# Re-spacing the side work of a software-pipelined attention pass on one Trainium2 core

## The chip, the cores and the metric

The kernel runs on one core of a Trainium2 chip. Its engines are TensorE (PE; its weight loads are PEld), VectorE (DVE), ScalarE (ACT), GpSimd (POOL) and SyncE (SP, which only issues DMAs here). Each runs its own instruction stream in order and waits on semaphores. The metric is the device time in microseconds, median of three runs.

## The reference

Two residual blocks on x (8 x 512 x 512, float32). First cross-attention with a context of 8 x 1601 x 512 and 16 heads of 32, whose query and output projections are int8-quantised; then a mixture of eight experts, two for each token.

```python
x = x + _L0_xattn_ref(_layernorm(x), ctx_2048, ...)
#   q = _qdq(x) @ _qdq(wq).T + bq;  k, v = split(cond @ wkv.T + bkv)
#   attn = softmax(q k^T / sqrt(32));  o = attn v;  out = _qdq(o) @ _qdq(wp).T + bp
x = x + _L0_ffn_ref(_layernorm(x), w_gate, wi_0, wi_1, wo)
#   top 2 of 8 experts, silu(x wi_0) * (x wi_1) @ wo, weighted by softmax
```

## The kernel before

**Slots.** `attention_pass` is one long software pipeline. Its clock is the *slot*: one pair of key tiles (two of 128 keys) against one head's 512 queries. A head has 7 slots, a *unit* (four heads) has `SLOTS` = 28, a batch has four units, so 112 slots; with eight batches the main part has 896 slots (`LAST`), and 48 slots of prologue and of epilogue stand around it. Below, "slot 88" means slot 88 of a batch's 112, and unit 0 is slots 0 to 27, unit 1 28 to 55, unit 2 56 to 83, unit 3 84 to 111.

**The core work of a slot s.** PE makes the scores of s (L493); ACT takes their exponentials (L642); DVE subtracts the high half to get the low half (`low_probabilities`, L764, both inputs in SBUF); PE multiplies the probabilities of slot s-3 with the values (L604, `LAG` = 3). There are two score buffers and four probability buffers. Scores of s wait for the exponentials of s-2.

**Key and value projections of the next unit.** PE spreads them over the 28 slots of the unit before (L510, L526), in eight jobs k0 v0 k1 v1 k2 v2 k3 v3. Each job ends in a copy of its high part on ACT and its low part on DVE (L770, L779), which frees the job's PSUM bank. There are three banks (`BANKS`). The keys then go through 12 DMAs of SP (`stack_keys`, L422) into `k_stack`, one set of 12 for ranges 0 to 2, one for range 3. The first waits stand at a unit's first slot, the second set is waited for by the scores of a unit's sixth slot (`LATE_GROUP`, so slots 5, 33, 61 and 89).

**Side work.** For the batch before: `normalise` (9 POOL instructions for a unit: L905, L909, L912), maximum, rounding (DVE L861), conversion to integers (`ints`, ACT L721), transposes (`turn`), the output projection (`project`, PE L545), its scaling (`y`, DVE L865), the residual (`x2`, POOL L956), statistics (DVE L870), the norm (POOL), and the normed rows for the expert stage (`centre`, `high` on ACT, `low` on DVE L883, `xn_turn` and `gate` on PE L558 and L568, `logits` on DVE L889). For the batch after: the norm of x, `q_round` (DVE L838), `q_ints` (ACT L700), `q_turn`, `q_project` (PE L586), `q_u` (DVE L844), `q_high` (ACT L714), `q_low` (DVE L849); and the context, 16 pieces, each loaded by SP into one of four buffers (L431), converted by ACT (L678), and its low part made by POOL (`context_low`, L402). SP loads piece n after POOL is done with piece n-4.

**The plan.** `Plan.__init__` writes for every slot which side work stands in it; each engine's loop then emits, slot by slot, the core instruction and after it what the plan has there. The order on an engine is fixed by this; nothing is timed, an instruction that waits holds all behind it on its engine. SP's loop has no core work to pace it: it runs ahead until a semaphore holds it. A side job on PE takes a bank when the plan's `free_from` says that one is free; at run time it waits (`begin`) for the instruction that frees the bank's last occupant. `FOLLOWS` gives the distance in slots from a PE job to what follows it.

Of the kernel before, what the change touches and what calls it, by code (L numbers as in the profile page):

```python
# [20 lines left out]
CC = C // P  # L21
QT = N // P
# [197 lines left out]
def steps_of(job):  # L220
# [5 lines left out]

OUT_SLOTS = dict(load=-6, bias=-2, round=0, ints=3, turn=6, stats=22)
OUT_SLOTS_END = dict(load=0, bias=4, round=0, ints=1, turn=2, stats=8)
NORM_SLOTS = dict(centre=0, high=1, low=2, xn_turn=7, xn_store=6)
NORM_SLOTS_END = dict(centre=0, high=1, low=2, xn_turn=3, xn_store=3)  # L230
QUANT_SLOTS = dict(q_round=0, q_ints=3, q_turn=6)
QUANT_SLOTS_FIRST = dict(q_round=0, q_ints=1, q_turn=2)
FOLLOWS = {
    "gate": dict(logits=1), "project": dict(y=1, x2=2, x2_store=8), "turn": dict(turned=1, project=4),
    "xn_turn": dict(xn_copy=1, gate=4), "q_turn": dict(q_turned=1), "q_project": dict(q_u=1, q_high=4, q_low=5, q_store=8),
}
# [7 lines left out]
class Plan:  # L244


    def __init__(self):
        self.table = {}
        for b in range(B):
            at = (NBLK * (b - 1)) * SLOTS if b else FIRST  # L250
            main = b > 0
            self.put("q_load", b, 0, at)
            self.put("q_aggregate", b, 0, at + (14 if main else 12))
            self.put("q_norm", b, 0, at + (15 if main else 12))
            self.put("q_scales", b, 0, at + (34 if main else 18))
            self.put("sx_store", b, 0, at + (36 if main else 18))
            self.put("sx_load", b, 0, at + (43 if main else 19))
            for m in range(QT):
                self.put("q_stats", b, m, at + (6 + 2 * m if main else 8 + m))
                self.put("q_centre", b, m, at + (24 + 2 * m if main else 13 + m))  # L260
                self.put("q_amax", b, m, at + (27 + 2 * m if main else 14 + m))
                for name, d in (QUANT_SLOTS if main else QUANT_SLOTS_FIRST).items():
                    self.put(name, b, m, at + d + (36 + 12 * m if main else 19 + 2 * m))
            for kb in range(NBLK):
                self.put("q_project", b, kb, at + (82 + 4 * kb if main else 30 + 2 * kb))

            at = NBLK * (b + 1) * SLOTS
            main = b + 1 < B
            self.put("scales", b, 0, at + (26 if main else 10))
            self.put("aggregate", b, 0, at + (88 if main else 29))  # L270
            self.put("norm", b, 0, at + (88 if main else 29))
            for m in range(QT):
                self.put("amax", b, m, at + (18 + 2 * m if main else 6 + m))
                for name, d in (OUT_SLOTS if main else OUT_SLOTS_END).items():
                    self.put(name, b, m, at + d + (28 + 12 * m if main else 11 + 3 * m))
                for name, d in (NORM_SLOTS if main else NORM_SLOTS_END).items():
                    self.put(name, b, m, at + d + (100 + 8 * m if main else 30 + 3 * m))

            for r in range(4):
                for c in range(CC):  # L280
                    at = (NBLK * b - 2) * SLOTS + 12 + 7 * r + (0, 2, 3, 5)[c] if b else FIRST + 6 + 2 * (CC * r + c)
                    self.put("context", b, CC * r + c, at)
                    self.put("context_load", b, CC * r + c, at - 6 if b else FIRST)

# [25 lines left out]
        for v in range(UNITS):  # L310
            self.put("normalise", v, 0, (v + 1) * SLOTS + (16 if v % NBLK == 2 else 5))
            self.put("queries", v, 0, (v - 1) * SLOTS + 16 if v else -4)
# [11 lines left out]
        for s in range(FIRST, END):  # L324
            inside = 0 <= s < LAST
            for job, m in slices.get(s, []):
                if m == 0:
                    assert min(free_from) <= s, (job, s)
                    start(job, self.end[job] + (3 if inside else 2))
                self.work.setdefault(s, []).append((job, m))  # L330
                if m == len(steps_of(job)) - 1:
                    self.finish[job] = len(self.finish) + 1
            for kind in FOLLOWS:
                waiting += [(kind, b, m) for b, m in self.at(kind, s)]
            while waiting and min(free_from) <= s and (not inside or alone_until <= s):
                job = waiting.pop(0)
                start(job, s + (4 if inside else 2))
                alone_until = s + 4
                self.finish[job] = len(self.finish) + 1
                self.work.setdefault(s, []).append((job, None))  # L340
                for name, d in (FOLLOWS if inside else FOLLOWS_END)[job[0]].items():
                    self.put(name, job[1], job[2], s + d)
# [10 lines left out]
def attention_pass(nc, k, t):  # L353
# [5 lines left out]
    with phase(nc) as (block, sem):  # L359
# [534 lines left out]
        def _(pool):  # L894
# [32 lines left out]
            for s in range(FIRST, END):  # L927
# [10 lines left out]
                for b, _ in plan.at("norm", s):  # L938
# [5 lines left out]
                    inverse_std(t["var"][:, :], t["rstd"][:, :]).then_inc(rooted, 1)  # L944
                for v, _ in plan.at("normalise", s):
                    normalise(v)
                for b, m in plan.at("bias", s):
# [957 lines left out]
```

## Time and profile before

| | us |
|---|---|
| median of 3 runs (lowest, highest) | 2275.39 (2265.57 to 2279.58) |
| the profiled execution, its own time | 2265.57 |
| its span in the trace | 2263.9 |
| of it before slot 0 of batch 0 | 134 |
| of it slots 0 to 895 | 1544 (134 to 1678) |
| of it the rest: epilogue, routing, experts, combine | 586 |

Busy over the span: PE 1835.3 us (81%), DVE 1737.2 (77%), ACT 1351.9 (60%), POOL 879.7 (39%). The page's digit rows show in tenths how busy an engine was in each fortieth of the span, and what TensorE clock was granted. In rows by stretch the number in brackets behind a busy time counts the instructions, and the last three numbers are the granted clock, the DMA share and GB/s. Stretches given in microseconds count from the span's start. The median of the runs is 9.8 us over the profiled execution.

### The profile page before, as it was taken

The numbers are of one execution on the slowest core, as the hardware profiler recorded it, in microseconds if no ns is written. First come the engines' busy times: TensorE is split into PE (matmuls) and PEld (weight loads), VectorE is DVE, ScalarE is ACT, GpSimd is POOL, SyncE is SP. The second block draws the span as 40 slices with busy tenths as digits, with TensorE's granted clock in tenths as the row PEclk, the third lists the DMA queues.
The fourth block names the chain that finished last, engine by engine and source line by source line (L and its number), as shares of the span: only waits on it lengthen the run. The fifth ranks groups of instructions, "written<-read, shape, count | busy, mean of one in ns | idle before, by whom it ended". The sixth has DMA issues, their size and how long they took to land. (4 is left out here: it accounts for less than half of the span.)

```text
span 2263.9 us, 60188 instructions
## 1 busy us (share of the span) xinstructions
PE 1835.3 (81%) x24804; PEld 1264.4 (56%) x24804; DVE 1737.2 (77%) x2304; ACT 1351.9 (60%) x1944; POOL 879.7 (39%) x821
## 2 busy tenths in 40 slices
PE   1479999998989998998989999899962569999920
PEld 1257776666667666666766666677641135555500
DVE  4469999999889998999999899899974734443434
ACT  0357877777678777777877777787664413232300
POOL 0011552563364346336434733653252022221156
PEclk9889999999999999999999999999985589999965
DMA  2322322332333233223323322322202534444368
GB/s 84 103 79 50 107 75 61 91 102 74 72 98 91 61 90 103 72 78 89 98 59 86 107 76 77 89 80 57 64 29 97 169 103 145 145 142 149 126 202 267
DMA packets 151106, 223.23 MB, mean 99 GB/s; under 512 B 29744, under 2 KB 82992, under 8 KB 150832
## 3 DMA queue, kind: packets, MB, share of 16 engines
q1 hardware_dynamic: 135344, 175.28, 26.7%
q0 software_dynamic: 10880, 35.66, 5.5%
q10 hardware_dynamic: 4608, 8.39, 1.0%
q8 instruction: 202, 3.31, 0.6%
q14 instruction: 72, 0.59, 0.1%
HBM read 119.05 MB, written 60.83 MB: 79 GB/s over the span
## 5 line engine op out<-in xcount | busy, mean ns | idle before, releaser
L764 DVE TENSOR_TENSOR a_p_low<-a_p 128x1024 f16<-128x1024 f32 (+1 forms) x896 | 1095.4, 1245 | 135.7 <-ACT a_p L642 127.3
L642 ACT ACTIVATE a_p<-ps_s 128x1024 f32<-128x1024 f32 (+1 forms) x896 | 862.5, 967 | 382.8 <-PE ps_s L493 375.1
L493 PE MATMUL ps_s<-a_q_stack,a_k_stack 96*128 96x512 f16 (+1 forms) x1664 | 514.7, 384 | 80.7 <-DMA a_k_stack<-a_k_parts 58.2
L604 PE MATMUL ps_o<-a_v,a_p 128*128 128x65 f16 (+1 forms) x6656 | 447.6, 194 | 17.5 <-ACT a_o_sums L668 8.1
L604 PE MATMUL ps_o<-a_v,a_p_low 128*128 128x65 f16 (+1 forms) x6656 | 447.4, 194 | 0.0
L526 PEld LDWEIGHTS ps_p<-wkv,a_ctx 128*128 128x128 f16 x4992 | 330.3, 99 | 163.3 <-DVE a_v L779 56.4
L526 PE MATMUL ps_p<-wkv,a_ctx 128*128 128x128 f16 x4992 | 379.5, 222 | 42.0 <-DVE a_v L779 41.7
L604 PEld LDWEIGHTS ps_o<-a_v,a_p 128*128 128x128 bf16 (+1 forms) x6656 | 352.4, 98 | 98.3 <-DVE a_p_low L764 24.8
L510 PE MATMUL ps_p<-a_ctx,wkv 128*128 128x384 f16 (+2 forms) x1536 | 348.2, 337 | 37.3 <-DVE a_ctx L402 34.6
L604 PEld LDWEIGHTS ps_o<-a_v,a_p_low 128*128 128x128 f16 (+1 forms) x6656 | 317.9, 98 | 0.0
L510 PEld LDWEIGHTS ps_p<-a_ctx,wkv 128*128 128x128 f16 x1536 | 148.1, 98 | 185.0 <-DVE a_ctx L402 31.3
L402 POOL TENSOR_TENSOR a_ctx<-a_ctx_raw,a_ctx 128x384 f16<-128x384 f32 (+2 forms) x112 | 171.1, 1541 | 115.8 <-ACT a_ctx L678 114.9
L905 POOL TENSOR_TENSOR a_o_full<-a_o_sums 128x128 f32<-128x128 f32 x128 | 136.9, 1098 | 201.9 <-ACT a_o_sums L668 201.9
L1674 PE MATMUL f_ph<-wi_parts,f_xt 128*128 x864 | 199.7, 381 | 2.6 <-DVE f_xt L1740 2.6
L1639 POOL DMA_INDIRECT f_xs<-d_xn,slots x72 | 68.0, 945 | 332.2 <-PE f_px L1663 242.3
L909 POOL TENSOR_TENSOR a_o_full<-a_o_full,o_inv 128x128 f32<-128x128 f32 x128 | 139.3, 1118 | 84.3 <-DVE o_inv L786 83.6
L493 PEld LDWEIGHTS ps_s<-a_q_stack,a_k_stack 96*128 96x128 f16 (+1 forms) x1664 | 114.2, 100 | 86.9 <-issue 82.8
L1746 DVE COPY f_it<-f_pi 128x512 f16<-128x512 f16 x72 | 30.6, 425 | 155.5 <-PE f_pi L1686 155.5
L956 POOL TENSOR_TENSOR a_o_full<-a_o_full,a_x_in 128x512 f32<-128x512 f32 x32 | 88.5, 2766 | 153.5 <-DVE a_o_full L865 153.5
L1674 PEld LDWEIGHTS f_ph<-wi_parts,f_xt 128*128 128x128 f16 x864 | 84.7, 98 | 105.5 <-issue 5.1
L1726 ACT ACTIVATE f_gate<-f_ph 128x256 f32<-128x256 f32 x72 | 27.7, 384 | 140.4 <-PE f_ph L1674 140.4
L950 POOL TENSOR_TENSOR a_x_in<-a_x_in,bp_row 128x512 f32<-128x512 f32 x32 | 54.3, 1696 | 131.2 <-DMA a_x_in<-in_x_dram 131.1
(219 smaller groups left out, 2041.0 us busy)
## 6 DMA issues: line engine op xcount, KB each, us to landing
a_k_stack<-a_k_parts SPq DMA_DIRECT2D x384, 80.0 KB, 2.1
d_ys<-f_y SPq DMA_DIRECT2D x72, 256.0 KB, 2.5
a_ctx_raw<-in_ctx_dram SPq DMA_DIRECT2D x64, 192.0 KB, 2.5
a_q_stack<-d_q_t SPq DMA_DIRECT2D x96, 128.0 KB, 3.5
a_xm<-in_x_dram SPq DMA_DIRECT2D x8, 1024.0 KB, 5.8
a_ctx_raw<-in_ctx_dram SPq DMA_DIRECT2D x32, 256.0 KB, 4.7
d_q_t<-a_q_parts SPq DMA_DIRECT2D x32, 256.0 KB, 2.7
d_q_full<-a_xm SPq DMA_DIRECT2D x32, 256.0 KB, 2.9
```

The lines of the kernel that those rows point to most:

```text
L402: eng.tensor_tensor(t["ctx"][:, 1, c, a:e], t["ctx_raw"][p % NRAW][:, 0:e - a], t["ctx"][:, 0, c, a:e], ALU.subtract).then_inc(ctx_split, 1)
L493: mm = pe.matmul(t["ps_s"][s % 2][0:r, n * N:(n + 1) * N], t["k_stack"][v % 2][0:TERMS * DH, j, kt * P:kt * P + r], t["q_stack"][v % 2][0: ...
L510: mm = pe.matmul(bank(job)[:, 0:e - a], t["wkv"][:, w_part, c, c0:c0 + P], t["ctx"][:, x_part, c, a:e], start=(m == 0), stop=(m == TERMS * ...
L526: mm = pe.matmul(bank(job)[:, n * P:(n + 1) * P], t["ctx"][:, x_part, c, kt * P:(kt + 1) * P], t["wkv"][:, w_part, c, c0:c0 + P], start=(m ...
L604: mm = pe.matmul(t["ps_o"][:, q * VC:(q + 1) * VC], part[0:r, n * N + q * P:n * N + (q + 1) * P], val, start=(g == 0 and n == 0 and low == ...
L642: act.activation(t["p"][s % NP][0:r, 0:len(tiles) * N], t["ps_s"][s % 2][0:r, 0:len(tiles) * N], ACT.Exp, scale=float(DH) ** -0.5 / WSCALE ...
L764: dve.tensor_tensor(t["p_low"][s % NP][0:r, 0:n], full, high, ALU.subtract).then_inc(lows, 1)
L905: last = pool.tensor_tensor(heads[:, j], sums[:, j, :, 0:DH], sums[:, j, :, DH:2 * DH], ALU.add)
L909: last = pool.tensor_tensor(heads[:, j], heads[:, j], t["o_inv"][:, v, j, :, None].to_broadcast([P, QT, DH]), ALU.mult)
L956: pool.tensor_tensor(t["o_full"][b % 2][:, m, :], t["o_full"][b % 2][:, m, :], t["x_in"][i % 2][:, :], ALU.add).then_inc(x2_ready, 1)
L1639: pool.indirect_dma_start(out=xs[n % NX][:, :], out_offset=None, in_=t["xn"][:, :], in_offset=bass.IndirectOffsetOnAxis(ap=t["slots"][:, n ...
L1674: last = pe.matmul(ps_h[n % 2][:, :], xt[n % 2][:, x_part, c, :], t["wi"][:, bass.ds(e, 1), w_part, c, :].rearrange("p a f -> p (a f)"), s ...
```

## The change

Only the plan changes, and where `normalise` is called. No instruction is added or removed. Slots are given as slots of the batch.

- The side work of a batch is spaced otherwise: `q_round` is at 38, 43, 48, 53 (it was at 36, 48, 60, 72), `q_project` at about 61, 70, 79, 88 (82, 86, 90, 94), `centre` at 93, 98, 103, 108 (100, 108, 116, 124), the output rows 13 slots apart instead of 12, the statistics 18 instead of 22 slots behind the rounding, the norm at 83 instead of 88.
- Shorter distances: `ints` and `q_ints` 1 slot behind the rounding instead of 3, `turn` and `q_turn` 3 instead of 6, `xn_turn` 4 instead of 7, `q_high` 2 instead of 4 behind `q_project`, `project` and `gate` 3 instead of 4, the stores nearer to what they store.
- Context pieces 4 slots earlier, at 64 to 90 instead of 68 to 94, and their loads 5 slots ahead of them instead of 6.
- The plan takes a projection's bank as free 2 slots after its end instead of 3, a side job's after 2 instead of 4, and side jobs may follow each other at 2 slots instead of 4.
- `normalise` always runs in the slot of `invert` (5, 33, 61, 89). Before, that of unit 2 ran at 100 instead of 89. Within a slot it stands behind the context pieces and ahead of `bias` and `x2`, as before.

```diff
-OUT_SLOTS = dict(load=-6, bias=-2, round=0, ints=3, turn=6, stats=22)
+OUT_SLOTS = dict(load=-6, bias=-2, round=0, ints=1, turn=3, stats=18)
-NORM_SLOTS = dict(centre=0, high=1, low=2, xn_turn=7, xn_store=6)
+NORM_SLOTS = dict(centre=0, high=1, low=2, xn_turn=4, xn_store=5)
-QUANT_SLOTS = dict(q_round=0, q_ints=3, q_turn=6)
+QUANT_SLOTS = dict(q_round=0, q_ints=1, q_turn=3)
 FOLLOWS = {
-    "gate": dict(logits=1), "project": dict(y=1, x2=2, x2_store=8), "turn": dict(turned=1, project=4),
-    "xn_turn": dict(xn_copy=1, gate=4), "q_turn": dict(q_turned=1), "q_project": dict(q_u=1, q_high=4, q_low=5, q_store=8),
+    "gate": dict(logits=1), "project": dict(y=1, x2=2, x2_store=6), "turn": dict(turned=1, project=3),
+    "xn_turn": dict(xn_copy=1, gate=3), "q_turn": dict(q_turned=1), "q_project": dict(q_u=1, q_high=2, q_low=3, q_store=5),
 }
...
-            self.put("q_norm", b, 0, at + (15 if main else 12))
-            self.put("q_scales", b, 0, at + (34 if main else 18))
-            self.put("sx_store", b, 0, at + (36 if main else 18))
+            self.put("q_norm", b, 0, at + (16 if main else 12))
+            self.put("q_scales", b, 0, at + (36 if main else 18))
+            self.put("sx_store", b, 0, at + (37 if main else 18))
...
-                self.put("q_centre", b, m, at + (24 + 2 * m if main else 13 + m))
-                self.put("q_amax", b, m, at + (27 + 2 * m if main else 14 + m))
+                self.put("q_centre", b, m, at + (26 + 2 * m if main else 13 + m))
+                self.put("q_amax", b, m, at + (28 + 2 * m if main else 14 + m))
...
-                    self.put(name, b, m, at + d + (36 + 12 * m if main else 19 + 2 * m))
+                    self.put(name, b, m, at + d + (38 + 5 * m if main else 19 + 2 * m))
...
-                self.put("q_project", b, kb, at + (82 + 4 * kb if main else 30 + 2 * kb))
+                self.put("q_project", b, kb, at + (61 + 9 * kb if main else 30 + 2 * kb))
...
-            self.put("aggregate", b, 0, at + (88 if main else 29))
-            self.put("norm", b, 0, at + (88 if main else 29))
+            self.put("aggregate", b, 0, at + (83 if main else 29))
+            self.put("norm", b, 0, at + (83 if main else 29))
...
-                    self.put(name, b, m, at + d + (28 + 12 * m if main else 11 + 3 * m))
+                    early = 4 if main and name == "stats" and m == QT - 1 else 0
+                    self.put(name, b, m, at + d - early + (28 + 13 * m if main else 11 + 3 * m))
...
-                    self.put(name, b, m, at + d + (100 + 8 * m if main else 30 + 3 * m))
+                    self.put(name, b, m, at + d + (93 + 5 * m if main else 30 + 3 * m))
...
-                    at = (NBLK * b - 2) * SLOTS + 12 + 7 * r + (0, 2, 3, 5)[c] if b else FIRST + 6 + 2 * (CC * r + c)
+                    at = (NBLK * b - 2) * SLOTS + 8 + 7 * r + (0, 2, 3, 5)[c] if b else FIRST + 6 + 2 * (CC * r + c)
-                    self.put("context_load", b, CC * r + c, at - 6 if b else FIRST)
+                    self.put("context_load", b, CC * r + c, at - 5 if b else FIRST)
...
-            self.put("normalise", v, 0, (v + 1) * SLOTS + (16 if v % NBLK == 2 else 5))
...
-                    start(job, self.end[job] + (3 if inside else 2))
+                    start(job, self.end[job] + 2)
...
-                start(job, s + (4 if inside else 2))
-                alone_until = s + 4
+                start(job, s + 2)
+                alone_until = s + 2
...
-                for v, _ in plan.at("normalise", s):
-                    normalise(v)
+                if s > LAG + 2 and (s - LAG - 2) % SLOTS == 0 and s <= LAST + LAG + 2:
+                    normalise((s - LAG - 2) // SLOTS - 1)
```

## Rows read from the trace of the kernel before

**Rows 1.** The page's digit rows, each digit a fortieth of the span.

```profile
PE   1479999998989998998989999899962569999920
DVE  4469999999889998999999899899974734443434
PEclk9889999999999999999999999999985589999965
```

**Rows 2.** By stretch: length; PE, PEld, DVE, ACT, POOL busy; clock; DMA.

```profile
134.00:309.00 175.00, 170.59 (x2681) 125.92 (x2680) 162.57 (x176) 138.18 (x190) 71.30 (x56) 0.99 0.28 75
...
705.00:905.00 200.00, 181.82 (x2816) 133.91 (x2815) 182.00 (x211) 150.96 (x212) 95.12 (x86) 0.97 0.29 84
...
1678.00:1730.00 52.00, 18.03 (x184) 11.44 (x184) 19.95 (x43) 20.77 (x30) 17.23 (x30) 0.58 0.21 76
```

**Rows 3.** The same view over the four units of batch 3.

```profile
705.00:752.60 47.60, 43.63 (x722) 32.92 (x721) 44.23 (x59) 36.95 (x50) 16.32 (x22) 1.00 0.28 78
752.60:801.20 48.60, 44.78 (x702) 32.79 (x701) 47.22 (x56) 36.63 (x52) 15.48 (x14) 1.00 0.22 59
801.20:852.20 51.00, 46.40 (x700) 33.95 (x698) 45.81 (x46) 38.39 (x57) 28.73 (x19) 0.97 0.32 90
852.20:905.30 53.10, 47.31 (x702) 34.35 (x700) 45.05 (x53) 38.99 (x56) 34.59 (x32) 0.94 0.35 104
```

**Rows 4.** Waits in batch 3: us in total, times, longest.

```profile
PE ps_s L493 <- DMA a_k_stack<-a_k_parts: 8.4, 4, 5.3
PE ps_p L526 <- DVE a_v L779: 7.8, 5, 2.4
```

**Rows 5.** SP's timeline around slot 88 of batch 3: start, us, instruction.

```profile
854.93 9.17 SPq L422 DMA_DIRECT2D a_k_stack<-a_k_parts  x12
```

**Rows 6.** PE's timeline at the same place.

```profile
865.47 1.01 PE L493 MATMUL ps_s<-a_q_stack,a_k_stack 96*128 96x512 f16 x2 [5.27 <-DMA a_k_stack<-a_k_parts]
```

**Rows 7.** POOL's timeline ahead of it, slots 78 to 88.

```profile
842.35 6.65 POOL L956 TENSOR_TENSOR a_o_full<-a_o_full,a_x_in 128x512 f32<-128x512 f32 x1 [2.35 <-DVE a_o_full L865]
848.97 10.64 POOL L402 TENSOR_TENSOR a_ctx<-a_ctx_raw,a_ctx 128x384 f16<-128x384 f32 x6
```

**Rows 8.** Groups of batch 3, by form: busy us, mean ns of one.

```profile
L764 DVE TENSOR_TENSOR a_p_low<-a_p 128x1024 f16<-128x1024 f32 x97 | 127.1, 1329 | 16.9 <-ACT a_p L642 16.3
...
L905 POOL TENSOR_TENSOR a_o_full<-a_o_sums 128x128 f32<-128x128 f32 x16 | 17.6, 1129 | 21.3 <-ACT a_o_sums L668 21.3
L909 POOL TENSOR_TENSOR a_o_full<-a_o_full,o_inv 128x128 f32<-128x128 f32 x16 | 16.7, 1075 | 9.8 <-DVE o_inv L786 9.7
...
L956 POOL TENSOR_TENSOR a_o_full<-a_o_full,a_x_in 128x512 f32<-128x512 f32 x4 | 12.5, 3115 | 20.6 <-DVE a_o_full L865 20.6
...
L586 PE MATMUL ps_p<-a_xq_t,wq_t 128*128 128x512 bf16 x16 | 4.9, 435 | 0.0
...
L844 DVE SCALAR_TENSOR_TENSOR a_xm<-ps_p,sq,a_sx_row 128x512 f32<-128x512 f32 x4 | 3.0, 741 | 0.0
...
L721 ACT ACTIVATE a_oq<-a_o_full,a_unround 128x512 bf16<-128x512 f32 x4 | 2.9, 731 | 0.0
...
L558 PE MATMUL ps_p<-id,a_xn_parts 128*128 128x128 f16 x32 | 2.4, 219 | 0.0
...
L568 PE MATMUL ps_p<-gate,a_xn_t 128*128 128x16 f16 x32 | 1.4, 170 | 0.0
```

**Rows 9.** Timeline of batch 3: one projection, then values, scores, exponentials.

```profile
811.41 1.03 PE L545 MATMUL ps_p<-wp_t,a_oq_t 128*128 128x512 bf16 x4
...
812.27 0.29 PE L604 MATMUL ps_o<-a_v,a_p 128*128 128x65 f16 x4
...
812.76 0.60 PE L493 MATMUL ps_s<-a_q_stack,a_k_stack 96*128 96x512 f16 x2
...
813.39 1.02 ACT L642 ACTIVATE a_p<-ps_s 128x1024 f32<-128x1024 f32 x1 [1.41 <-PE ps_s L493]
```

**Rows 10.** DVE's timeline in the epilogue.

```profile
1693.69 0.75 DVE L883 SCALAR_TENSOR_TENSOR a_xn_parts<-a_o_full,a_rstd,a_xn_parts 128x512 f16<-128x512 f32 x1 [2.60 <-ACT a_xn_parts L742]
```

## The prediction, made blind

> **What bounds the kernel now.** I read the digit rows of the page first: from the fourth to the thirtieth slice PE and DVE both stand at 8 or 9 tenths, at a clock of 9 tenths; nothing else in the span comes near [rows 1]. That is the attention pass. Busy time by stretch says how full it is. Batch 3 lasts 200.0 us with PE busy 181.8 and DVE 182.0; batch 0, which has no output work of a batch before it, takes 175.0 us with PE at 170.6, so it is bound by PE; the epilogue has all engines mostly idle [rows 2]. So a middle batch has two engines with the same load and some 18 us in which each stands idle, not at the same moments. A plan that moves side work about can win back only from these 18 us, six times over (batches 1 to 6 carry both kinds of side work), so 108 us at the very most; and it can add to them.
>
> The unit rows tell the units apart. Unit 1 has DVE busy 47.2 of 48.6 us: DVE is the bound. Unit 0 (44.2 of 47.6) and unit 2 (45.8 of 51.0) are mixed. Unit 3 is the longest, 53.1 us, with PE at 47.3 and DVE at 45.1 [rows 3]. The waits name two causes on PE: the keys, waited for four times a batch, 8.4 us in all and 5.3 the longest; and a projection that waits for DVE to free its bank, 7.8 us [rows 4]. The longest wait for keys is at slot 88 [rows 6].
>
> **Why the keys are late at slot 88.** SP issues the 12 DMAs of the last key range in 9.2 us, and only from 854.9 us on [rows 5]. In the program's order they stand in slot 83, behind the load of context piece 11 (which waits for POOL's piece 7) and the store of `x2`. POOL made `x2` of the last rows at 842.35, which took 6.65 us, and then six pieces in 10.64 us, 1.77 each [rows 7]; in order, the first three of these are pieces 5, 6 and 7. So SP is held until 849.0 + 3 x 1.77 = 854.3.
>
> **The change, part by part.**
>
> *Late keys.* The pieces come 4 slots earlier and their loads one slot nearer. Now `x2` stands in slot 76 behind piece 7, and the last load ahead of the key DMAs of slot 83 is piece 13's, which waits for piece 9: two pieces behind `x2` (8 and 9) instead of three. That releases SP 1.8 us earlier: term -1.8 a batch. Bounds: 0 (piece 7, now ahead of `x2`, makes it start later by its own 1.77), and down to the mean of the other three waits, (8.4 - 5.3) / 3 = 1.0, so -4.3.
>
> One rule bears on this stretch. The row: `x2` took 6.65 us there, while the other three of the batch took (12.5 - 6.65) / 3 = 1.95 [rows 7, 8]. The Trainium skill, SBUF — State Buffer, section Who interferes with whom, says that a DVE instruction with two SBUF inputs and a GpSimd instruction that reads SBUF exclude each other for the whole instruction; L764 is such a one. The trace agrees in kind with it. By that rule POOL is slow wherever DVE has a backlog, which is taken up as a rival below.
>
> *Moved load.* Prices: a DVE side instruction over 128 x 512 0.74 us, the row of `q_u` (I price `q_low`, `low`, `stats`, `q_round` and `q_amax` alike), PE's `q_project` 4.9 / 4 = 1.2, `xn_turn` with `gate` (2.4 + 1.4) / 4 = 0.95 [rows 8]. Counted from the slots:
> - Unit 0 loses two `xn_turn` and `gate` (PE -1.9) and on DVE one `q_amax`, two `low`, and three short `logits` (about -2.7, the `logits` at a quarter of one). It gains 1.9 at least: -1.9.
> - Unit 1 gets two more `q_round` and one `q_amax` on DVE, which bounds it with 1.4 us to spare: 3 x 0.74 = +2.2.
> - Unit 2 gets two `q_u`, three `q_low`, one `stats` and the aggregate (priced as one), less two `q_round`: DVE +5 x 0.74 = +3.7, to 49.5 of 51.0; PE +2.4. Idle of DVE there is 5.2 and can't all be filled, as part of it is the wait for keys of slot 60, to which I leave 1.9. Between +0.4 (49.5 + 1.9 - 51.0) and +3.7; nearer the first: +1.5.
> - Unit 3 loses on DVE what unit 2 gets and gets two `low` and the `logits`; PE loses two `q_project` (-2.4) and gets two pairs of `xn_turn` and `gate` (+1.9). PE bounds it: -0.5.
>
> Together +1.3. `normalise` of unit 2 goes from slot 100 to 89 and delays only piece 15, which is wanted by k3 at slot 105; behind it on POOL stand nothing else till then. The norm at 83 makes POOL wait for DVE with pieces 12 to 14 behind it; these are wanted at 105 too. Both cost nothing; without that cover of some 7 slots PE would wait for the remainder.
>
> *Banks, PE behind DVE.* Working out the plan's banks from the diff: before, no side job or projection in batches 1 to 6 begins less than two slots after the slot in which its bank is freed. After, seven a batch begin one slot after it; three are freed by ACT and fit. Four are freed by DVE: `project` at slot 74 (bank of a `q_project`, freed by `q_u` at 73) and three `xn_turn` (freed by `logits`). DVE's slot starts 1.02 after ACT's (the exponentials), then L764 takes 1.33, then `q_u` 0.74 [rows 8]: its end is 3.1 us after ACT began slot 73, plus whatever backlog DVE has. From there PE needs project, values, scores and ACT's exponentials until DVE's next core work: 812.27 - 811.41 = 0.86, 0.49, 0.63, 1.02 [rows 9], together 3.0. DVE has one L764 of 1.33 in that time: it stands idle for 1.7. For `logits`, a short instruction, PE arrives nearly when it is done: 0.3 each, between 0 and 0.6. Term 1.7 + 0.9 = +2.6; bounds 0 (if DVE is ahead of PE there) and 1.7 + 1.8 = 3.5. The waits at two slots' distance, the 7.8 us of today, I cost at nothing gained: two L764 (2.66 us) nearly fill the 3.0 us, DVE is busy while PE waits, so it is DVE's load that shows there. These waits go away in part, but DVE's work does not.
>
> *ACT behind DVE.* `ints`, `q_ints` and `q_high` now stand one slot behind the DVE instruction that they wait for: 12 times a batch. ACT begins slot s, on average 200 / 112 = 1.79 us after s-1, its exponentials end at 2.8; DVE is done at 1.02 + 1.33 + 0.74 = 3.1 plus backlog. So ACT waits a little, then 0.73 for the conversion, then 1.02 for exponentials [rows 8, 9], 4.85 after the start, when DVE has been idle since 3.1 + 1.33 = 4.4: 0.5 at most where DVE bounds, nothing where PE does. Held up behind ACT are the exponentials, and behind them PE, which has two score buffers as cover. I take 0.2 each: +2.4; bounds 0 and +6.
>
> *Stores, moved loads of x and norms.* They lie beside the core work with queues that have room; nothing. SP has one more cause to wait at slot 80 (`x2` store), which the piece chain covers. Batches 0 and 7 are PE-bound or light: nothing. In the epilogue two `low` with their gates of batch 6 fall away, for one of which DVE had stood idle 2.6 us [rows 10]: -2.
>
> **Sum.** A batch: -1.8 + 1.3 + 2.6 + 2.4 = +4.5; six batches +27, epilogue -2: +25. The profiled execution took 2265.57, so 2290.6; that execution lay 9.8 under the median of 2275.39, so the median of after would be 2300. The bounds of the terms are -4.3, +0.2, 0, 0 at one end and 0, +3.5, +3.5, +6 at the other: -4.1 to +13 a batch, -27 to +76 in all.
>
> **Rivals.**
> - *The bank waits were real.* The 7.8 us of PE's waits at two slots are lost time, since PE is as loaded as DVE, and the new plan gives these value projections a bank that was freed long before. Then -7.8 stands in place of the two terms for waits: -1.8 + 1.3 - 7.8 = -8.3, times six and less 2 is -52: 2223. For it: PE is busy 181.8 of 200. Against: unit 1, where such waits stand, has DVE busy 47.2 of 48.6.
> - *No difference.* The one-slot distances fit within the slack: -1.8 + 1.3 = -0.5 a batch, -5 in all: 2270. For it: unit 3 and 0, where most `xn_turn` stand, are not DVE's. Against: 7 of the 16 one-slot waits lie in unit 1, which DVE bounds.
> - *POOL falls behind.* From slot 61 to 76 POOL now has a `normalise` of (17.6 + 16.7) / 4 = 8.6 us without its last instruction, an `x2` and a `bias` at some 2 each, and eight pieces of 1.77 [rows 7, 8]: 8.6 + 4 + 14.2 = 26.8 us in 15 slots of 1.79 = 27, where it had five pieces before. If it is late at `x2` by 3 us more, the keys of slot 88 come 3 later instead of 1.8 earlier: +4.8 a batch, +29: 2330. It decides once POOL starts that `x2` after its data is there.
>
> **How the numbers follow.** Forecast 0.42, bank waits real 0.20, no difference 0.23, POOL behind 0.15. PREDICTED is the forecast, whose own range is 2283 to 2325. The range that leaves out no more than 0.2 cuts the far half of the fast case and the end of the slow: 2238 to 2340. About 1% (23 us) is what a measurement can tell from no change. Of the forecast 0.30 lies over 2298 and 0.12 below; with POOL that makes slower 0.45; the fast case and 0.02 of the even one faster, 0.22; the rest 0.33.
>
> **What would show it.** Right: PE's wait for keys at slot 88 falls to some 3.5 us; DVE's busy time stays near 182 a batch, unit 2 and 1 grow and 0 and 3 shrink; ACT shows waits of its L700, L721 and L714 for DVE, and PE one for `q_u` at slot 74. Wrong: a batch under 196 us with DVE's idle time down means that the bank waits were real; a wait for keys at 88 over 5.3 means POOL; a batch at 200 with waits of ACT below 1 us in all means that one slot is enough.

## The result, and the profile after

| | before | after |
|---|---|---|
| median (lowest to highest) | 2272.30 us (2265.57 to 2279.58), 4 runs | 2341.72 us (2340.61 to 2349.36), 4 runs |
| ratio, 95% interval | | 1.0312 (1.0271 to 1.0353): slower |
| the profiled execution, its own time | 2265.57 | 2346.39 |

The forecast was 2300, range 2238 to 2340. The direction was right. The loss is 69 us by the medians, where 25 were forecast, and the time lies just above the range.

The page of the kernel after, its busy rows and the digit rows that answer to [rows 1]:

```profile
PE 1863.3 (79%) x24804; PEld 1275.1 (54%) x24804; DVE 1737.7 (74%) x2304; ACT 1349.1 (58%) x1944; POOL 823.3 (35%) x821
...
PE   1479898989888888988888898889973269999920
...
PEclk8689999999999999999999999999985569999965
```

DVE's work over the span is the same (1737.2 before, 1737.7 now). The span is 80.8 us longer. Busy time by stretch says where: batch 0, batches 1 to 6, batch 7 and the epilogue (columns as in [rows 2]).

```profile
134.00:318.60 184.60, 172.68 (x2681) 126.22 (x2680) 163.77 (x176) 138.25 (x191) 61.46 (x56) 0.99 0.27 70
318.60:1573.40 1254.80, 1104.69 (x16882) 807.22 (x16880) 1094.12 (x1256) 903.48 (x1272) 548.76 (x516) 0.98 0.29 80
1573.40:1757.20 183.80, 163.97 (x2578) 119.71 (x2576) 160.77 (x173) 131.27 (x173) 56.71 (x57) 0.95 0.17 47
...
1757.20:1809.00 51.80, 18.10 (x157) 10.81 (x153) 18.28 (x38) 16.57 (x24) 17.20 (x30) 0.55 0.20 66
```

The same view of the kernel before, for its batch 0, batches 1 to 6 and batch 7:

```profile
134.30:309.30 175.00, 170.59 (x2682) 125.88 (x2681) 162.57 (x176) 138.20 (x191) 71.30 (x56) 0.99 0.28 75
309.30:1502.40 1193.10, 1085.80 (x16849) 799.91 (x16848) 1094.47 (x1252) 901.65 (x1265) 574.74 (x516) 0.98 0.30 84
1502.40:1677.90 175.50, 158.78 (x2579) 116.83 (x2576) 159.69 (x173) 131.51 (x173) 77.06 (x57) 0.99 0.18 49
```

Batches 1 to 6 take 61.7 us more (10.3 each), batch 0 9.6 and batch 7 8.3. In the six batches DVE is busy 1094 us in both kernels, so the whole growth is time in which DVE stands idle: 98.6 us became 160.7. The waits over these batches (us in total, times, longest; the largest first, lines left out at the dots) name what it is idle for:

```profile
ACT a_p L642 <- PE ps_s L493: 207.9, 277, 3.9
DVE a_p_low L764 <- ACT a_p L642: 152.3, 173, 3.2
...
ACT a_oq L721 <- DVE a_o_full L861: 37.1, 24, 3.4
ACT a_xq L700 <- DVE a_xm L838: 34.9, 13, 4.3
...
PE ps_p L558 <- DVE logits L889: 23.7, 17, 2.1
...
PE ps_p L537 <- ACT a_oq L721: 18.3, 9, 2.6
...
PE ps_p L578 <- ACT a_xq L700: 13.4, 12, 1.8
...
PE ps_p L558 <- DVE a_xn_parts L883: 12.0, 6, 2.6
...
ACT a_q_parts L714 <- DVE a_xm L844: 11.4, 14, 1.8
...
PE ps_p L545 <- DVE a_xm L844: 8.5, 6, 2.0
PE ps_s L493 <- DMA a_k_stack<-a_k_parts: 8.0, 10, 1.5
```

The kernel before, same view over its six batches:

```profile
ACT a_p L642 <- PE ps_s L493: 283.1, 329, 6.2
...
DVE a_p_low L764 <- ACT a_p L642: 89.0, 114, 3.7
...
PE ps_s L493 <- DMA a_k_stack<-a_k_parts: 49.2, 23, 5.3
PE ps_p L526 <- DVE a_v L779: 40.4, 28, 2.4
```

The two PE waits of [rows 4] are all but gone (49.2 to 8.0 and 40.4 to nothing). In their place stand five waits of PE that were not there and are over 8 us each, 75.9 us together, and three of ACT, 83.4 us. DVE's wait for exponentials, which come behind them, rises by 63.3, close to the 61.7 of the time. PE's waits both shrink and grow; DVE's, with its work unchanged, add up to the loss.

**One such place.** Timeline of the kernel after in batch 3 around slot 68, behind the rounding of an output row (slot 67). DVE (start, us, instruction):

```profile
859.95 1.76 DVE L849 SCALAR_TENSOR_TENSOR a_q_parts<-a_xm,bq,a_q_parts 128x512 f16<-128x512 f32 x1
861.64 2.18 DVE L764 TENSOR_TENSOR a_p_low<-a_p 128x1024 f16<-128x1024 f32 x1
863.74 1.37 DVE L861 TENSOR_SCALAR a_o_full<-a_o_full,a_o_mul 128x512 f32<-128x512 f32 x1
865.03 1.21 DVE L764 TENSOR_TENSOR a_p_low<-a_p 128x1024 f16<-128x1024 f32 x1
...
867.80 1.66 DVE L764 TENSOR_TENSOR a_p_low<-a_p 128x1024 f16<-128x1024 f32 x1 [0.44 <-ACT a_p L642]
```

ACT, same kernel and place:

```profile
861.15 0.57 ACT L652 ACTIVATE a_k_parts<-ps_p,bk 128x384 f16<-128x384 f32 x1
865.14 0.72 ACT L721 ACTIVATE a_oq<-a_o_full,a_unround 128x512 bf16<-128x512 f32 x1 [3.41 <-DVE a_o_full L861]
865.77 0.57 ACT L642 ACTIVATE a_p<-ps_s 65x512 f32<-65x512 f32 x1
```

PE, same kernel and place:

```profile
866.01 0.38 PE L537 MATMUL ps_p<-idb,a_oq 128*128 128x128 bf16 x4 [2.55 <-ACT a_oq L721]
```

DVE is behind with its queue: `q_low`, a core subtraction and the rounding stand in a row and end at 865.1. ACT reached the conversion of that rounding at 861.7 and stands 3.41 us with the exponentials of the next slot behind it. PE reached the transposes two slots later and stands 2.55 us with values and scores behind it. DVE then works off what had been ready (to 867.4) and stands idle 0.44 us for the next exponentials. So a wait of 3.41 us on ACT cost DVE far less than its length here. That ACT and PE would have gone on at the old distances of 3 and 6 slots, and DVE caught up, is argued from this place; the runs below test it.

**A second place,** slot 102 of the same batch, where the transposes of a normed row (`xn_turn`) take the bank that `logits` frees at slot 101. PE, then ACT, then DVE, lines left out at the dots:

```profile
929.15 0.62 PE L558 MATMUL ps_p<-id,a_xn_parts 128*128 128x128 f16 x8 [1.08 <-DVE logits L889]
...
930.10 0.60 PE L493 MATMUL ps_s<-a_q_stack,a_k_stack 96*128 96x512 f16 x2
...
930.73 1.02 ACT L642 ACTIVATE a_p<-ps_s 128x1024 f32<-128x1024 f32 x1 [2.31 <-PE ps_s L493]
...
931.78 1.23 DVE L764 TENSOR_TENSOR a_p_low<-a_p 128x1024 f16<-128x1024 f32 x1 [1.55 <-ACT a_p L642]
```

PE waits 1.08 us for a bank. Behind that wait stand the transposes themselves, values and scores; ACT has nothing to exponentiate for 2.31 us, and DVE is idle for 1.55.

### The profile page after: what moved, and what is told of

Same layout as the page of the kernel before. It is cut to its first block and busy times, and to the rows that moved or that the text cites. A ratio compares the mean times of both kernels' runs of the same rounds, so it can differ in the third digit from the quotient of the medians.

```text
span 2344.7 us, 60188 instructions
## 1 busy us (share of the span) xinstructions
PE 1863.3 (79%) x24804; PEld 1275.1 (54%) x24804; DVE 1737.7 (74%) x2304; ACT 1349.1 (58%) x1944; POOL 823.3 (35%) x821
## 5 line engine op out<-in xcount | busy, mean ns | idle before, releaser
L764 DVE TENSOR_TENSOR a_p_low<-a_p 128x1024 f16<-128x1024 f32 (+1 forms) x896 | 1094.3, 1237 | 214.0 <-ACT a_p L642 206.7
L493 PE MATMUL ps_s<-a_q_stack,a_k_stack 96*128 96x512 f16 (+1 forms) x1664 | 522.0, 389 | 59.7 <-issue 20.8
L510 PE MATMUL ps_p<-a_ctx,wkv 128*128 128x384 f16 (+2 forms) x1536 | 355.7, 342 | 36.2 <-DVE a_ctx L402 34.2
L905 POOL TENSOR_TENSOR a_o_full<-a_o_sums 128x128 f32<-128x128 f32 x128 | 117.8, 948 | 437.2 <-ACT a_o_sums L668 437.2
L402 POOL TENSOR_TENSOR a_ctx<-a_ctx_raw,a_ctx 128x384 f16<-128x384 f32 (+2 forms) x112 | 164.9, 1485 | 83.3 <-ACT a_ctx L678 83.3
L956 POOL TENSOR_TENSOR a_o_full<-a_o_full,a_x_in 128x512 f32<-128x512 f32 x32 | 93.3, 2916 | 184.4 <-DVE a_o_full L865 184.4
L909 POOL TENSOR_TENSOR a_o_full<-a_o_full,o_inv 128x128 f32<-128x128 f32 x128 | 94.1, 763 | 63.7 <-DVE o_inv L786 63.1
L1697 PE MATMUL f_py<-wo_parts,f_it 128*128 x432 | 104.9, 379 | 0.0
```

Source lines behind the costliest of these rows:

```text
L402: eng.tensor_tensor(t["ctx"][:, 1, c, a:e], t["ctx_raw"][p % NRAW][:, 0:e - a], t["ctx"][:, 0, c, a:e], ALU.subtract).then_inc(ctx_split, 1)
L493: mm = pe.matmul(t["ps_s"][s % 2][0:r, n * N:(n + 1) * N], t["k_stack"][v % 2][0:TERMS * DH, j, kt * P:kt * P + r], t["q_stack"][v % 2][0: ...
L510: mm = pe.matmul(bank(job)[:, 0:e - a], t["wkv"][:, w_part, c, c0:c0 + P], t["ctx"][:, x_part, c, a:e], start=(m == 0), stop=(m == TERMS * ...
L764: dve.tensor_tensor(t["p_low"][s % NP][0:r, 0:n], full, high, ALU.subtract).then_inc(lows, 1)
L905: last = pool.tensor_tensor(heads[:, j], sums[:, j, :, 0:DH], sums[:, j, :, DH:2 * DH], ALU.add)
L909: last = pool.tensor_tensor(heads[:, j], heads[:, j], t["o_inv"][:, v, j, :, None].to_broadcast([P, QT, DH]), ALU.mult)
```

## The experiments

Three theories: **the distances** (each wait at a short distance passes DVE's backlog to ACT and PE, which hold core work), **the banks** (the new rule on free banks makes PE wait), **the spacing** (side work put closer or onto DVE's full units). Times are medians; a difference "to after" is to 2341.7. Medians of the kernel before lay between 2272.0 and 2273.4 beside all these runs.

**The conversions' distances undone.**

```diff
-OUT_SLOTS = dict(load=-6, bias=-2, round=0, ints=1, turn=3, stats=18)
+OUT_SLOTS = dict(load=-6, bias=-2, round=0, ints=3, turn=6, stats=18)
-QUANT_SLOTS = dict(q_round=0, q_ints=1, q_turn=3)
+QUANT_SLOTS = dict(q_round=0, q_ints=3, q_turn=6)
```

> The changed kernel with the integers three slots behind the rounding and their transposes at six again (ints=3, turn=6, q_ints=3, q_turn=6), all else as changed. Theory 'chain' (the time goes where ACT waits for DVE's rounding and PE for ACT's integers, one or two slots behind): most of the waits of the transposes and of ACT's integers go, some 4 to 5 us a batch over eight batches: 2342 falls to 2300 to 2315. Theory 'banks' (PE waits for PSUM banks that the plan takes as free too early): 2335 to 2345. Theory 'spacing' (DVE's load is packed into units 1 and 2): 2335 to 2345.

Measured 2315.6, ratio 1.0181 (1.0163 to 1.0199): 26 us back, at the edge of what the chain theory gave.

**The same, and the normed rows' distances undone.**

```diff
-NORM_SLOTS = dict(centre=0, high=1, low=2, xn_turn=4, xn_store=5)
+NORM_SLOTS = dict(centre=0, high=1, low=2, xn_turn=7, xn_store=6)
```

> As the run before, and the transposes of the normed rows at seven slots again (xn_turn=7, xn_store=6). Theory 'chain': a further 2 us a batch, 2285 to 2300. Theory 'banks': waits of xn_turn for the logits stay, 2330 to 2345. Theory 'spacing': 2330 to 2345.

Measured 2268.2, ratio 0.9977 (0.9963 to 0.9991): 74 us back, more than the whole loss and more than the chain theory had expected.

**Those short distances alone, in the kernel before.** The two edits above the other way round, `stats` left at 22.

> The kernel before with only the short distances (ints=1, turn=3, q_ints=1, q_turn=3, xn_turn=4, xn_store=5). Theory 'chain': 2272 rises to 2310 to 2330. Theories 'banks' and 'spacing': within 8 us of the kernel before.

Measured 2262.2, ratio 0.995 (0.993 to 0.997). The chain theory had 2310 to 2330 here and missed. In the old spacing the short distances cost nothing; they gain half a per cent. So a distance has no price of its own: it depends on what stands around it.

**The bank rule alone, in the kernel before.**

```diff
-                    start(job, self.end[job] + (3 if inside else 2))
+                    start(job, self.end[job] + 2)
-                start(job, s + (4 if inside else 2))
-                alone_until = s + 4
+                start(job, s + 2)
+                alone_until = s + 2
```

> The kernel before with only the plan's bank rule changed (a bank free 2 slots after a projection's end, 2 after a side job, side jobs 2 apart). Theory 'banks': 2272 rises by 20 us or more. Theory 'chain': within 8 us of the kernel before; if the value projections' waits for DVE (7.8 us a batch) were lost time and go, it would be some 20 to 40 us faster.

Measured 2262.0, ratio 0.9941 (0.9925 to 0.9957): a small gain. The rule by itself, in the old spacing, is out as a cause. But in that spacing it makes no bank be taken one slot after it is freed (by the plan of this kernel, batch 3), so the run says nothing of such banks; the packed kernels below do.

**Only the normed rows' distances undone.** `xn_turn=7, xn_store=6` in after.

> The changed kernel with only the transposes of the normed rows at seven slots again (xn_turn=7, xn_store=6). If the chain of the normed rows costs its 47 us by itself: 2342 falls to 2290 to 2300. If what the two parts cost together is not their sum (one wait hides the other): 2310 to 2330.

Measured 2292.4, ratio 1.0076 (1.0058 to 1.0095): 49 us back. With the 26 of the conversions that makes 75, and both together gave 74: the two add. Busy time by unit puts each in its place. Unit 3 of batch 3 with `xn_turn` at 7, then unit 1 of batch 3 with the conversions' distances undone:

```profile
878.70:927.50 48.80, 43.45 (x689) 32.07 (x687) 44.17 (x53) 39.46 (x58) 21.43 (x28) 1.00 0.31 90
```

```profile
772.30:821.10 48.80, 45.79 (x700) 33.38 (x701) 46.97 (x54) 38.00 (x54) 16.96 (x14) 0.97 0.23 57
```

In after these two units take 54.3 and 53.9 us; the other three units of the batch are within 2.2 us of after's in either kernel. By the plan the edit takes away more than the short way from `low` to `xn_turn`: the three transposes a batch that took a bank one slot behind `logits` are gone too. The 49 us are for both.

**The normed rows spread again.** `100 + 8 * m` for `93 + 5 * m` in after.

> The changed kernel with the normed rows 8 slots apart from slot 100 again, but their transposes still at four slots. Theory 'distance alone' (four slots from centre to transposes are too few wherever they stand): stays at 2335 to 2345. Theory 'distance and packing' (the four rows in slots 93 to 111, each pair of transposes into a bank that the logits freed one slot before): falls to 2290 to 2305.

Measured 2308.0, ratio 1.0152 (1.0123 to 1.018): 34 us back, slightly less than expected. `xn_turn` is still two slots behind `low` here, while the banks taken one slot behind `logits` are gone by the plan. Distance and spacing are two handles on one loss.

**Short distances and bank rule together, in the kernel before.**

> The kernel before with the short distances and the bank rule, spacing as before. Each of the two alone took 10 us off. If the loss needs only these two together: 2300 or more. If it needs the new spacing, so that side jobs really follow at one slot: 2250 to 2265.

Measured 2265.0, ratio 0.9958 (0.9941 to 0.9974). Together they are harmless too; the loss needs the new spacing.

**`FOLLOWS` undone in after.**

```diff
-    "gate": dict(logits=1), "project": dict(y=1, x2=2, x2_store=6), "turn": dict(turned=1, project=3),
-    "xn_turn": dict(xn_copy=1, gate=3), "q_turn": dict(q_turned=1), "q_project": dict(q_u=1, q_high=2, q_low=3, q_store=5),
+    "gate": dict(logits=1), "project": dict(y=1, x2=2, x2_store=8), "turn": dict(turned=1, project=4),
+    "xn_turn": dict(xn_copy=1, gate=4), "q_turn": dict(q_turned=1), "q_project": dict(q_u=1, q_high=4, q_low=5, q_store=8),
```

> The changed kernel with the old FOLLOWS (project and gate at 4 slots, q_high 4, q_low 5, the stores at 8). If one slot between q_u and q_high and the near gate carry part of the loss: 2342 falls by 10 to 25 us. If not, it stays within 8 us.

Measured 2306.0, ratio 1.0142 (1.0117 to 1.0167): 36 us back, more than expected.

**Only `q_high`, `q_low` and `q_store` undone** (4, 5, 8).

> The changed kernel with only q_high=4, q_low=5, q_store=8 again, gate and project left at 3. Restoring all of FOLLOWS gave 36 us back. If ACT's wait for q_u one slot behind is the larger part of that: 20 us or more below 2342. If the near gate and project are: within 12 us of 2342.

Measured 2318.7, ratio 1.0195 (1.0171 to 1.0219): 23 of those 36.

**Packing without short distances, in the kernel before.** The bank rule, and

```diff
-            self.put("aggregate", b, 0, at + (88 if main else 29))
-            self.put("norm", b, 0, at + (88 if main else 29))
+            self.put("aggregate", b, 0, at + (83 if main else 29))
+            self.put("norm", b, 0, at + (83 if main else 29))
-                    self.put(name, b, m, at + d + (100 + 8 * m if main else 30 + 3 * m))
+                    self.put(name, b, m, at + d + (93 + 5 * m if main else 30 + 3 * m))
```

with `stats=18`, `gate=3` and `xn_turn` left at 7.

> The kernel before with the bank rule and only the normed rows moved as in the change (norm at 83, rows at 93 to 108, gate at 3, statistics 18 slots behind the rounding); transposes still at 7 slots. Theory 'distance and packing': packing alone costs little, within 15 us of 2265 (which the bank rule alone gave). Rival 'packing alone' (unit 3 has no room for the rows): 2290 or more.

Measured 2240.2, ratio 0.9847 (0.9822 to 0.9872): faster than both kernels, the fastest of all that were run, and below what either theory had expected.

**The same with `xn_turn=4, xn_store=5`.**

> The run before with xn_turn=4 and xn_store=5 and nothing else. Theory 'distance and packing': 30 to 50 us over the run before, as in the changed kernel; PE waits 5 to 6 us a batch for its transposes at slots 97, 102, 107 and 0. Rival (the cost needs the moved query work too): within 10 us of the run before.

Measured 2292.8, ratio 1.0088 (1.0066 to 1.0111): 52.6 us for one distance. Unit 3 of batch 3 and the waits of batches 1 to 6, with `xn_turn` at 7:

```profile
843.80:894.10 50.30, 46.25 (x723) 33.70 (x725) 47.93 (x59) 42.47 (x62) 35.25 (x30) 1.00 0.40 118
```

```profile
DVE a_p_low L764 <- ACT a_p L642: 67.4, 107, 2.3
PE ps_p L526 <- DVE a_v L779: 33.1, 22, 2.5
```

and with `xn_turn` at 4:

```profile
860.30:915.80 55.50, 46.38 (x730) 33.94 (x731) 45.52 (x58) 42.44 (x62) 28.56 (x30) 1.00 0.35 104
```

```profile
DVE a_p_low L764 <- ACT a_p L642: 110.7, 143, 1.8
...
PE ps_p L558 <- DVE logits L889: 26.1, 17, 2.1
PE ps_p L558 <- DVE a_xn_parts L883: 11.7, 6, 2.6
```

PE's transposes now wait for a bank (`logits`) and for data (`low`), and DVE's wait for exponentials is 43 us longer. Note also the `a_v` waits: 33 us of them, at two slots, stand in the fastest kernel of all.

**Data or bank?** In the packed plan, `xn_turn` and `gate` were set so that the plan gives one kind of short wait without the other: `xn_turn=5` with `gate=3`, three slots behind `low`, has three banks taken one slot behind `logits`; `xn_turn=4` with `gate=2`, two slots behind `low`, has none; `xn_turn=7` with `gate=5`, five slots behind `low`, has two.

> rows_packed with xn_turn=5 (xn_store stays 6). By the plan the same three transposes as with 4 go into a bank freed by the logits one slot before, at 103, 108 and 1. Theory 'bank': 2275 to 2295, near the 2293 of four slots. Theory 'data' (PE waits for DVE's low part, two slots ahead): 2240 to 2255.

> rows_packed with xn_turn=4 and gate=2 (xn_store stays 6): no transposes follow the logits at one slot, the gate follows its own transposes' copy on ACT. Theory 'data': 2280 to 2300. Theory 'bank': 2245 to 2262. If both waits carry it: between.

> rows_packed with gate=5, transposes at seven slots: the data is early, and two transposes a batch (at 107 and 5) follow the logits in their bank at one slot. Theory 'bank': 2260 to 2275. Theory 'data': 2236 to 2248.

Measured, against 2240.2 of the packed plan: 2264.5 (+24; ratio to before 0.9962, 0.9945 to 0.9978), 2279.9 (+40; 1.0026, 1.0009 to 1.0043) and 2251.2 (+11; 0.9906, 0.988 to 0.9932). PE's waits of the first, then of the second, over batches 1 to 6:

```profile
PE ps_p L558 <- DVE logits L889: 20.0, 18, 1.6
...
PE ps_p L558 <- DVE a_xn_parts L883: 4.6, 6, 1.0
```

```profile
PE ps_p L568 <- ACT a_xn_t L750: 18.5, 18, 1.5
...
PE ps_p L558 <- DVE a_xn_parts L883: 13.1, 6, 2.7
```

The first and the third lie between the ranges of the two theories, the second at the edge of the data theory's. Bank waits alone carry a loss: in the first, 20.0 + 4.6 us of waits stand beside +24, and in the third kernel 10.3 us of them in batches 1 to 6 beside +11. The second does not isolate the data wait, since `gate` at 2 brought a wait of its own, for ACT's copy (18.5 us); 13.1 + 18.5 of waits stand beside +40. In the first and the third the new waits of PE cost about what they are long, in the second somewhat more. How the 52.6 us of `xn_turn=4` divide between bank and data stays open.

**The conversions' short distances in the packed plan.** `ints=1, turn=3, q_ints=1, q_turn=3`.

> rows_packed (2240) with ints=1, turn=3, q_ints=1, q_turn=3, statistics at 18 as there. If ACT's waits one slot behind DVE are paid where the query rounding is spread 12 slots apart: 2255 to 2270. If, as in the kernel before, they bring the residual forward and relieve the keys: 2228 to 2240, the fastest of all.

Measured 2242.9, ratio 0.9877 (0.9851 to 0.9902): +3, with intervals that overlap: no difference shown, and between the two ranges expected. The roundings are spaced there as in the kernel before, so these distances too are harmless in one spacing and cost 26 us in the other.

**Short distances with the context 4 slots earlier, in the kernel before.**

```diff
-                    at = (NBLK * b - 2) * SLOTS + 12 + 7 * r + (0, 2, 3, 5)[c] if b else FIRST + 6 + 2 * (CC * r + c)
+                    at = (NBLK * b - 2) * SLOTS + 8 + 7 * r + (0, 2, 3, 5)[c] if b else FIRST + 6 + 2 * (CC * r + c)
-                    self.put("context_load", b, CC * r + c, at - 6 if b else FIRST)
+                    self.put("context_load", b, CC * r + c, at - 5 if b else FIRST)
```

> The kernel before with the short distances (2262 alone) and the context pieces of the change (4 slots earlier, loads at 5). If an earlier context relieves SP and the keys of slot 88 beyond what the short distances did: 2250 to 2258. If the keys there are no longer late for SP's sake: 2258 to 2268.

Measured 2261.7, ratio 0.9957 (0.9935 to 0.9979), against 2262.2 without it: nothing. But the short distances had already taken most of the keys' lateness away: PE's waits for keys over the six batches were 17 us without this edit and 14 with it. What the 49.2 us of the kernel before were worth, this run does not show.

**All distances undone in after.** `OUT_SLOTS`, `QUANT_SLOTS`, `NORM_SLOTS` (except `stats`) and `FOLLOWS` as before; new spacing, bank rule, context and `normalise` stay.

> The changed kernel with every distance long again (ints, turns, xn_turn, FOLLOWS); its new spacing, bank rule, context and normalise stay. With ints, turns and xn_turn alone back it took 2268. If the new spacing is good and only distances cost: 2235 to 2255. If the spacing of the query work costs by itself: 2260 to 2275.

Measured 2248.6, ratio 0.9893 (0.985 to 0.9935). Batch 0, batches 1 to 6, batch 7:

```profile
132.60:311.80 179.20, 171.79 (x2681) 125.75 (x2680) 162.78 (x176) 137.62 (x190) 73.24 (x56) 0.99 0.27 73
311.80:1489.50 1177.70, 1079.57 (x16865) 795.91 (x16864) 1078.85 (x1256) 901.28 (x1271) 617.13 (x516) 0.99 0.31 85
1489.50:1663.00 173.50, 159.51 (x2585) 117.08 (x2584) 157.89 (x172) 131.09 (x172) 64.97 (x57) 0.98 0.18 50
```

This splits the change. The distances cost 93 us (2341.7 - 2248.6): by the stretches 77.1 in batches 1 to 6, 5.4 in batch 0, 10.3 in batch 7. The rest of the change gains 23 us (2272.0 before beside these runs). The parts of the 93 overlap: `FOLLOWS` gave 36 us back by itself and only 20 once the other distances were undone (2268.2 to 2248.6). The distance edits also move which job takes which bank. By the plans after has four banks a batch that are taken one slot behind the DVE instruction that frees them, and this kernel still has five, with PE waits of 10.8 us for `logits` and 9.9 for `q_u` over the six batches. So in the new spacing, too, the bank rule does not lose the time by itself.

**The queries spread again.** `q_round` at 36 + 12 a piece and `q_project` at 82 + 4, in after.

> The changed kernel with the query work in its old slots (q_round 12 apart from 36, q_project at 82 to 94), distances short as changed. Theory 'distance where DVE is packed': units 1 and 2 lose DVE's load and with it ACT's waits, 2305 to 2325. If the distances cost wherever they are: 2335 to 2345.

Measured 2330.9, ratio 1.0256 (1.021 to 1.0301): 11 us back, between the two ranges expected. The moved queries carry little of the loss. Which other part of the new spacing makes the conversions' distances cost 26 us stays open.

Not tried: after with the old bank rule, so the cost in it of the banks taken at one slot is not known; and after with only `normalise` moved back.

## Why the prediction was wrong in size

| term, six batches and epilogue | forecast | what the runs showed |
|---|---|---|
| late keys | -11 | the wait at slot 88 of batch 3 went from 5.27 to 0.62, all waits for keys over six batches from 49.2 to 8.0; no run shows what that is worth by itself |
| moved load | +8 | not by itself; with the bank rule, the keys and the rest, distances undone, the six batches gain 15 (1193.1 to 1177.7) |
| ACT one slot behind, conversions (8 a batch) | +10 | 26, with the transposes behind them |
| ACT one slot behind, `q_high` (4 a batch) | +5 | 23, with `q_low` and `q_store` |
| `project` at 74 and three `xn_turn` | +10 and +5 | 8.5 of waits at `project`; 49 for `xn_turn`, bank and data |
| batches 0 and 7 | 0 | +18, of it 16 by the distances |
| epilogue | -2 | 52.0 to 51.8 |

The measured parts overlap and so don't add up; those that were undone one by one are differences of medians, with batches 0 and 7 in them.

- **Late keys.** The mechanism held. The first wait of PE for keys at slot 88 of batch 3 in after:

```profile
902.00 0.59 PE L493 MATMUL ps_s<-a_q_stack,a_k_stack 96*128 96x512 f16 x2 [0.62 <-DMA a_k_stack<-a_k_parts]
```

  That is 4.65 less where 1.8 was forecast, beyond the bound of -4.3 that was worked for the whole term. By the timelines 2.5 of it is the forecast step: SP begins the key DMAs 10.1 us after POOL began `x2`, at 892.31 and 882.24, where it was 12.6 (854.93 and 842.35). `x2` itself took 6.66 again. Of the rest, 0.9 lies between the first key DMA and the scores, and 1.3 is PE coming later, which no step foresaw. The rival in which POOL falls behind wanted over 5.3 here: it is out.
- **Moved load.** Units of batch 3 in after, against [rows 3]:

```profile
740.70:786.00 45.30, 41.99 (x690) 31.64 (x688) 42.61 (x57) 32.20 (x42) 16.89 (x22) 1.00 0.26 69
786.00:839.90 53.90, 48.23 (x726) 34.90 (x724) 49.43 (x56) 39.06 (x55) 16.97 (x14) 0.97 0.26 60
839.90:894.20 54.30, 47.73 (x720) 34.09 (x717) 49.66 (x49) 39.88 (x60) 35.54 (x23) 1.00 0.41 115
894.20:948.50 54.30, 44.72 (x687) 32.88 (x687) 41.48 (x51) 39.54 (x58) 21.19 (x27) 0.97 0.27 76
```

  DVE's load moved as counted (unit 0 44.2 to 42.6, unit 1 47.2 to 49.4, unit 2 45.8 to 49.7, unit 3 45.1 to 41.5). Unit 0 shrank by 2.3 (forecast 1.9), and units 1 and 2 grew by 5.3 and 3.3, about twice the 2.2 and 1.5 forecast. Unit 3 was to shrink and grew by 1.2, with PE and DVE both less loaded than before: with the distance of `xn_turn` undone the unit takes 48.8.
- **The step that failed.** The prediction costed a wait at distance one as DVE's end less the arrival of ACT or PE, with DVE's backlog at nothing, 0.2 or 0.3 us each. It wrote "plus whatever backlog DVE has" and then left it out. The backlog was there: at slot 68 three instructions, and ACT waited 3.41 us. It also priced only the first follower. `ints` at 1 delays ACT, but `turn` at 3 then delays PE for ACT, and `xn_turn` at 4, two slots behind `low`, was costed only for its bank, at 0.3 us each, where the bank waits came to 23.7 us in 17, 1.4 each. PE's `a_oq` (18.3), `a_xq` (13.4) and `a_xn_parts` waits (12.0) stood in no term: 43.7 us.
- **"It is DVE's load that shows there"**, on the bank waits at two slots: the runs speak for it. The waits vanished in after (40.4 us) while the time rose, and they stand at 33 us in the fastest kernel. In the kernel before with short distances they are down to 1.0 us of 40.4, and the time fell by 11 where the rival had 47 for them. So the rival by which they were real, 2223, is out. Their price alone was not measured. What the prediction didn't draw from it: DVE is idle for want of exponentials, so what holds ACT or PE counts from the moment at which DVE has run dry.
- **Three banks freed by ACT "fit"**: nothing in the runs speaks against it; `PE ps_p L545 <- ACT a_xq_t L707` came to 1.8 us in all.
- **The rival "no difference"** is out as well: it wanted a batch at 200 us with ACT's new waits below 1 us, and batch 3 took 207.8, with 15.0 us of them.
- **Batches 0 and 7 "PE-bound or light: nothing"** was wrong. Batch 0 carries the next batch's roundings and batch 7 the output rows, at the same short distances. The distances cost 5.4 of the 9.6 us in batch 0; the other 4.2 are of the rest of the change and not explained. In batch 7, where DVE has slack, the distances cost 10.3 us, more than the 8.3 it grew by: ACT and PE wait for one instruction, not for DVE's average load.
- **The clock.** Of the 79.6 us that slots 0 to 895 grew by, PE's idle time takes 53.4 and its busy time 26.2, with the same instructions. In batches 1 and 7 the granted clock went from 0.98 and 0.99 to 0.95, and PE's busy time rose by 8.4 us (179.6 to 188.0) and 5.2 us (158.8 to 164.0). The five batches between had 0.97 to 0.99 before and 0.98 after. In batch 1 the clock is below 1.00 in 7 of 24 stretches of 8.9 us; in the lowest, at 372.0, it is 0.72, a mean of full clock (2.4 GHz) and the lower level (1.2 GHz), and in the stretch before it PE was busy 6.12 us. This was in no term. With the distances undone batch 7 is at 0.98 again.

One rule of the Trainium skill was weighed, from SBUF — State Buffer, section Who interferes with whom. In after L764 took 2.18 us at 861.64 against a mean of 1.33 [rows 8], while POOL ran two context pieces from 861.13 to 864.83. By that rule they exclude each other. The trace agrees in kind, since both are stretched: the two pieces took 1.85 each, and the one at 866.93 took 1.45. The prediction used this for a slow POOL and left out its other side. The three DVE instructions ahead of the conversion at slot 68 took 5.31 us together (1.76, 2.18 and 1.37) beside POOL's work, where the shortest of the same kinds in this batch took some 2.6 (0.89, 1.21 and 0.47). So most of ACT's 3.41 us there may be this stretch; that it makes the backlog elsewhere was not tested.

## What to carry to other kernels

- In a software pipeline the distance from producer to consumer is to be held against the producer's backlog at that place, not its average load, and each further consumer is priced too, down to the core work that stands behind it. A distance that is free with side work spread out may cost 50 us once it is packed. A buffer that is taken again soon after it is freed is such a distance too.
- To find the loss, take the engine with equal busy time in both kernels and look at what it is idle for. To find the cause, undo one distance at a time; that also shows whether the rest of a change is a gain worth keeping, as it was here (0.9893, and 0.9847 with only the rows packed).

## What was not expected

- Short distances in the old spacing made the kernel faster (0.995, 0.993 to 0.997). PE's wait for keys at slot 88 is shorter there (9.1 us over six batches, against 25.5), as the output row's residual stands earlier in POOL's and SP's order; that this is the reason was not shown.
- Equal work, unlike busy time. With all distances undone DVE's instructions of the six batches took 1078.9 us, against 1094.1 in after, and POOL's 617.1 against 548.8. The instructions are the same, 1256 and 516. Only their placing beside each other differs, and it moved DVE, which bounds much of the pass, by 15 us and POOL by 68 the other way.
